# Two attention layers: TensorE's blocks and VectorE's small work in another order, part of it on GpSimd, and matmuls on constants in TensorE's waits

## What was changed

It moves TensorE's blocks between other pairs, so that no pair has two long ones behind it. In layer 0 VectorE makes one float16 part of the maximum where it made three; in layer 1 the three parts are made by GpSimd in five dependent steps. GpSimd also applies the attention's norms and, in layer 0, adds the output bias to X. V's bias is folded into the output bias once at the start (a matmul of it with the output weights), and the 1 of layer 1's sum comes in as a bias of ScalarE's copy. The two additions to X become one. The transposed maxima and the final projection change their PSUM banks with this. And `keep_busy` puts matmuls of two constant tiles, whose outcome nobody reads, into TensorE's stream: 10 and 4 around the routing, 4 ahead of the experts, 12 ahead of layer 1, and in layer 1's slots ahead of the first batch 9 and then 13.

```diff
+        rows[r, 2] = 1.0 if r % KB == DH else 0.0
...
+        def keep_busy(pe, n):
+
+            for _ in range(n):
+                pe.matmul(S2[1][:, 1, 0, :], ones32[:, :], route_c[:, 0:2, :].rearrange("p a n -> p (a n)"), start=True, stop=True)
...
+                    if s == -1 and ly["position"]:
+                        keep_busy(pe, 6 if i == 5 else 1)
...
+                gate = s == B and ly["bias"]
                 pair(0)
                 if ffn and s == B:
                     pe.wait_ge(ly["exp_done"], 8 * B - 1)
                     ffn_start(ffn, -2)
+                if old:
+                    pe.wait_ge(ly["o_copied"], 4 * b - 1)
+                    pv(b - 1, par1, 3)
                 if cur:
-                    if old:
-                        pe.wait_ge(ly["o_copied"], 4 * b - 1)
-                    m_turn(b, par, 1, 1)
+                    if not old:
+                        pe.wait_ge(ly["v_copied"], b + 1)
+                    m_turn(b, par, 1)
+                pair(1)
+                if old:
+                    pe.wait_ge(ly["o_copied"], 4 * b)
+                    o_turn(0)
                 if new:
                     pe.wait_ge(ly["xn_ready"], b + 3)
-                    if older:
-                        pe.wait_ge(ly["x_added"], b - 1)
-                    elif old:
-                        pe.wait_ge(ly["o_copied"], 4 * b - 2)
-                    elif cur:
-                        pe.wait_ge(ly["mT_copied"], 2 * b + 1)
+                    if cur:
+                        pe.wait_ge(ly["mT_copied"], 2 * b + 2)
                     elif nxt:
-                        pe.wait_ge(ly["k_copied"], b + 2)
+                        pe.wait_ge(ly["q_copied"], b + 2)
                     else:
                         pe.wait_ge(ly["k_copied"], 1)
                     for q in range(QT):
                         mm = pe.transpose(M[0][:, q * P:(q + 1) * P], xn[par][:, q, :], eye[:, :])
                     mm.then_inc(ly["xnT_done"], 1)
-                pair(1)
-                if old:
-                    pe.wait_ge(ly["o_copied"], 4 * b - 1)
-                    if cur:
-                        pe.wait_ge(ly["mT_copied"], 2 * b + 2)
-                    pv(b - 1, par1, 3)
+                if gate:
+                    gate_products(pe, 0, 2)
+                pair(2)
...
+                pair(4)
+                if ffn and s == B - 1:
+                    ffn_start(ffn, -3)
+                if nxt and ly["bias"]:
+                    next_m_turn()
                 if cur:
                     if old:
                         pe.wait_ge(ly["aT_copied"], b)
+                    elif ly["bias"]:
+                        pe.wait_ge(ly["ob_made"], 1)
+                    pv(b, par, 0)
+                if nxt and ly["position"]:
+                    next_m_turn()
+                pair(5)
+                if nxt:
+                    pe.wait_ge(ly["mT_copied"], 2 * b + 3)
+                    for k in range(QT):
+                        mm = pe.matmul(M[0][:, k * D:(k + 1) * D], ctxT[par1][:, k * P:(k + 1) * P],
+                                       W["v", ly["index"]][:, :], start=True, stop=True)
+                    mm.then_inc(ly["v_done"], 1)
+                if old:
+                    if cur:
+                        pe.wait_ge(ly["o_copied"], 4 * b + 1)
+                    pe.wait_ge(ly["aT_copied"], b)
+                    for q in range(QT):
+                        mm = pe.matmul(M[1][:, q * D:(q + 1) * D], aT[:, q * P:(q + 1) * P], W["o", ly["index"]][:, :],
+                                       start=True, stop=True)
+                    mm.then_inc(ly["op_done"], 1)
+                pair(6)
+                if cur:
+                    if nxt:
+                        pe.wait_ge(ly["v_copied"], b + 2)
+                    else:
+                        pe.wait_ge(ly["mT_copied"], 2 * b + 2)
+                    pv(b, par, 1)
+                pair(7)
+                if cur:
+                    if old:
+                        pe.wait_ge(ly["x_added"], b)
                     else:
                         pe.wait_ge(ly["o_copied"], 4 * b + 1)
                     pv(b, par, 2)
...
+                act.activation(Osb[par][:, g, :], M[O_BANK[g]][:, 0:S], ACT.Identity,
+                               bias=rows[:, 2:3] if ly["position"] else 0.0).then_inc(ly["o_copied"], 1)
...
 
-            def parts(b, par, half):
-
-                own = nm[par][:, half, :, :, :].rearrange("p q i g -> p (q i) g")
-                part = [mparts[par][:, half, :, :, c, :].rearrange("p q i g -> p (q i) g") for c in range(PARTS)]
-                rest = mr[:, :, :].rearrange("p q (i g) -> p (q i) g", i=HG)
-                base = 6 * b + 3 * half
+            def shift(b, par, half):
+
                 v.wait_ge(ly["max_done"], 16 * b + 8 * half + 8)
-                if not (isinstance(b, int) and b < 2):
+                if b >= 2:
                     v.wait_ge(ly["mT_done"], 2 * b - 3 + half)
-                v.tensor_scalar(part[0], own, 1.0 / MROW, None, ALU.mult).then_inc(ly["own"], 1)
-                v.wait_ge(ly["own"], base + 1)
-                v.scalar_tensor_tensor(rest, own, 1.0 / MROW, part[0], ALU.mult, ALU.subtract).then_inc(ly["own"], 1)
-                v.wait_ge(ly["own"], base + 2)
-                v.tensor_copy(part[1], rest).then_inc(ly["own"], 1)
-                v.wait_ge(ly["own"], base + 3)
-                v.tensor_tensor(part[2], rest, part[1], ALU.subtract).then_inc(ly["m_parts"], 1)
+                v.tensor_scalar(mparts[par][:, half, :, :, 0, :].rearrange("p q i g -> p (q i) g"),
+                                nm[par][:, half, :, :, :].rearrange("p q i g -> p (q i) g"), 1.0 / MROW, None, ALU.mult) \
+                 .then_inc(ly["m_parts"], 1)
...
 
-                if cur:
-                    parts(b, par, 1)
+                if cur and ly["bias"]:
+                    shift(b, par, 1)
...
-                    norm_apply(v, b + 3, xn[1 - par], ly["xrstd"], ly["xn_ready"])
...
-                if old and ly["bias"]:
-                    for q in range(QT):
-                        i = v.tensor_tensor(X[:, (b - 1) * QT + q, :], X[:, (b - 1) * QT + q, :], ob[:, :], ALU.add)
-                    i.then_inc(ly["x_biased"], 1)
-                r(7)
-                if gathering:
-                    v.wait_ge(ly["xnT_done"], b + 2)
-                    norm_apply(v, b + 3, xn[1 - par], ly["xrstd"], ly["xn_ready"])
                 if old:
                     v.wait_ge(ly["op_done"], b)
                     if ly["bias"]:
                         v.wait_ge(ly["x_biased"], b)
-                    for q in range(QT):
-                        x = X[:, (b - 1) * QT + q, :]
-                        i = v.tensor_tensor(x, M[0][:, q * D:(q + 1) * D], x, ALU.add)
-                    i.then_inc(ly["x_added"], 1)
+                    x = X[:, (b - 1) * QT:b * QT, :].rearrange("p q d -> p (q d)")
+                    v.tensor_tensor(x, M[1][:, 0:S], x, ALU.add).then_inc(ly["x_added"], 1)
+                r(7)
...
+            def parts(b, par, half):
+
+                own = nm[par][:, half, :, :, :].rearrange("p q i g -> p (q i) g")
+                part = [mparts[par][:, half, :, :, c, :].rearrange("p q i g -> p (q i) g") for c in range(PARTS)]
+                rest = mr[:, :, :].rearrange("p q (i g) -> p (q i) g", i=HG)
+                base = 8 * b + 4 * half
+                pool.wait_ge(ly["max_done"], 16 * b + 8 * half + 8)
+                if b >= 2:
+                    pool.wait_ge(ly["mT_done"], 2 * b - 3 + half)
+                pool.tensor_scalar(rest, own, 1.0 / MROW, 0.0, ALU.mult, ALU.add).then_inc(ly["own"], 1)
+                pool.wait_ge(ly["own"], base + 1)
+                pool.tensor_copy(part[0], rest).then_inc(ly["own"], 1)
+                pool.wait_ge(ly["own"], base + 2)
+                pool.tensor_tensor(rest, rest, part[0], ALU.subtract).then_inc(ly["own"], 1)
+                pool.wait_ge(ly["own"], base + 3)
+                pool.tensor_copy(part[1], rest).then_inc(ly["own"], 1)
+                pool.wait_ge(ly["own"], base + 4)
+                pool.tensor_tensor(part[2], rest, part[1], ALU.subtract).then_inc(ly["m_parts"], 1)
...
+        def norm_apply_on_gpsimd(pool, ly, b, nxt, par):
+
+            pool.wait_ge(ly["xrstd"], b + 1)
+            if nxt:
+                pool.wait_ge(ly["xnT_done"], b - 1)
+            for q in range(QT):
+                i = pool.tensor_scalar(xn[par][:, q, :], X[:, b * QT + q, :], mv[:, q, 0:1], rstd[:, q:q + 1],
+                                       ALU.subtract, ALU.mult)
+            i.then_inc(ly["xn_ready"], 1)
...
+                if 0 <= s <= 5:
                     norm_root(pool, b + 3, ly["xvar"], ly["xrstd"])
+                    norm_apply_on_gpsimd(pool, ly, b + 3, nxt, 1 - par)
+                if nxt and ly["bias"]:
+                    pool.wait_ge(ly["ob_made"], 1)
```

(153 more changed lines are left out.)

112 lines of the change are left out of this document (49 added, 63 removed).

## The computation

```python
# layer 0
scores = jnp.einsum('bthd,bshd->bhts', wq, wk) / jnp.sqrt(jnp.float32(DH))   # projections with biases
probs = jax.nn.softmax(scores, axis=-1)
...
# layer 1
scores = scores + bias                       # slope of the head times distance of the positions
m = jnp.max(scores, axis=-1, keepdims=True)
e = jnp.exp(scores - m)
attn = e / (1.0 + jnp.sum(e, axis=-1, keepdims=True))
```

## Where the time went without the edit

| | |
|---|---|
| time, median of 3 | 465.37 us (463.16 to 466.32) |
| the profiled execution | 468.65 us, span 466.8 us |
| TensorE matmul busy | 346.8 us (74%) |
| VectorE busy | 344.3 us (74%) |
| ScalarE busy | 269.0 us (58%) |
| GpSimd busy | 89.0 us (19%) |
| chain that ended last | PE 48%, DVE 25%, issue 8%, ACT 8%, DMA 5%, POOL 4% |

### One profiled run, no edit

The page is one execution under the profiler, slowest core; times in us unless marked ns, Lnnn a source line. Parts: engine busy times, 40 slices in busy tenths (PEclk is TensorE's granted clock), DMA queues, the critical chain, the costliest instruction groups (busy, mean ns, idle before and its releaser), DMA issues.

```text
span 466.8 us, 9602 instructions
## 1 busy us (share of the span) xinstructions
PE 346.8 (74%) x3228; PEld 199.4 (43%) x3228; DVE 344.3 (74%) x1058; ACT 269.0 (58%) x473; POOL 89.0 (19%) x117
## 2 busy tenths in 40 slices
PE   1688888888877732999924588888888887787663
PEld 0233333343333531899921223433334333476561
DVE  5798999999986556466525798999999764359764
ACT  2227876777777400555501247777677557547785
POOL 3211110331001002744037510111011000011100
PEclk9999999999999965899985559999999769979996
DMA  6133232312211310454222211211121000000001
GB/s 146 57 104 99 66 110 84 102 32 79 84 53 49 114 34 17 120 148 118 45 53 67 77 32 45 62 45 34 50 64 38 18 5 4 0 1 1 25 22 45
DMA packets 36065, 27.43 MB, mean 59 GB/s; under 512 B 5952, under 2 KB 32064, under 8 KB 36016
## 3 DMA queue, kind: packets, MB, share of 16 engines
q1 hardware_dynamic: 32896, 23.51, 17.7%
q0 software_dynamic: 1248, 2.56, 2.7%
q10 hardware_dynamic: 1872, 0.72, 0.8%
HBM read 14.25 MB, written 4.13 MB: 39 GB/s over the span
## 4 chain that ended last, share of the span: by engine, by line
PE 48%; DVE 25%; issue 8%; ACT 8%; DMA 5%; POOL 4%; SPq 1%; ACTq 0%; DVEq 0%; POOLq 0%
DVE nm L635 14%; PE M L337 11%; PE S L286 8%; PE S L1202 4%; PE M L421 4%; PE S L1183 4%; PE S L1348 3%; POOL Pt L1107 2%; ACT Pt L514 2%; PE M L394 2%; PE M L1364 2%; PE M L464 2%; ACT spike L1410 2%; PE M L415 1%; DMA Pt<-sorted_y,slot 1%
## 5 line engine op out<-in xcount | busy, mean ns | idle before, releaser
L635 DVE TENSOR_REDUCE nm<-S 128x2 f32<-128x512 f32 x256 | 163.5, 685 | 19.2 <-PE S L286 17.9
L514 ACT ACTIVATE Pt<-S 128x1024 f32<-128x1024 f32 x128 | 130.3, 1021 | 63.4 <-PE S L295 62.0
L286 PE MATMUL S<-Kt,Qt 32*128 32x256 f16 x512 | 86.7, 302 | 37.4 <-DVE nm L635 27.9
L295 PE MATMUL S<-Qt,Kt 32*128 32x256 f16 x512 | 76.4, 286 | 0.0
L337 PE MATMUL M<-Pt,Vt 128*32 128x256 f32 x1024 | 72.8, 404 | 2.0 <-issue 1.1
L286 PEld LDWEIGHTS S<-Kt,Qt 32*128 32x128 f16 x512 | 24.0, 95 | 97.5 <-DVE nm L635 71.6
L613 POOL TENSOR_TENSOR rstd<-ve,mhalf 128x2 f32<-128x2 f32 x26 | 18.9, 728 | 216.9 <-DVE ve L601 216.9
L337 PEld LDWEIGHTS M<-Pt,Vt 128*32 128x32 f32 x1024 | 27.8, 113 | 27.7 <-issue 11.8
L1228 ACT ACTIVATE hf<-S,b1c 128x128 f32<-128x128 f32 x92 | 26.0, 372 | 17.6 <-PE S L1183 17.6
L502 ACT ACTIVATE Osb<-M 128x256 f32<-128x256 f32 x64 | 24.5, 383 | 17.7 <-PE M L337 17.7
L1100 POOL DMA_INDIRECT xt<-normed_x,source x23 | 22.4, 973 | 33.7 <-DVE source L1018 17.0
(11 more groups left out here) (166 smaller groups left out, 541.8 us busy)
## 6 DMA issues: line engine op xcount, KB each, us to landing
w_ff<-in_w SPq DMA_DIRECT2D x8, 512.0 KB, 4.0
ctxT<-in_ctxT SPq DMA_DIRECT2D x16, 128.0 KB, 2.7
Pt<-in_mask SPq DMA_DIRECT2D x8, 256.0 KB, 3.0
Qt<-q_hi SPq DMA_DIRECT2D x28, 64.0 KB, 1.9
Kt<-k_hi SPq DMA_DIRECT2D x28, 64.0 KB, 1.9
sorted_y<-ysb SPq DMA_DIRECT2D x23, 64.0 KB, 2.4
Kt<-k_lo SPq DMA_DIRECT2D x16, 64.0 KB, 1.9
Qt<-q_const SPq DMA_DIRECT2D x16, 64.0 KB, 2.1
```

Source lines behind the costliest of these rows:

```text
L286: mm = pe.matmul(S1[h % 2][:, q, :], Qt[b % NBUF][rows_of(h), h // HG, q * P:(q + 1) * P], Kt[b % NBUF][rows_of(h), h // HG, :], start=Tru ...
L295: mm = pe.matmul(S2[pair % 2][:, hh, k, :], Kt[b % NBUF][rows_of(h), h // HG, k * P:(k + 1) * P], Qt[b % NBUF][rows_of(h), h // HG, :], st ...
L514: act.activation(Pt[i // 2][:, 2 * j:2 * j + 2, :].rearrange("p a n -> p (a n)"), S2[i % 2][:, :, :, :].rearrange("p a k n -> p (a k n)"), ...
L635: v.tensor_reduce(nm[par][:, h // 8, :, h % HG, h // HG % 2], S1[h % 2][:, :, :], AX.X, ALU.max, negate=True)\
```

## Forecast, written ahead of the run

The prediction took both attentions to be bound by VectorE and TensorE in lockstep, with TensorE the bound after the change. From 465.4 us it took 18 us for slots and 3 us for constant matmuls: 444 us, range 434 to 456 us.

## Timing with the edit

The edit saved 3.3% of the run time.

The changed kernel takes 449.87 us (median of 10 runs, 448.01 to 451.47) against 465.85 us before (10 runs beside them, 462.19 to 469.56). The ratio is 0.967, with a 95% interval of 0.964 to 0.971. Its profiled execution took 448.06 us, with a span of 446.2 us.

A forecast was written before the change was run, and what follows sets the result against it.

The forecast's parts named there:

- TensorE and VectorE in lockstep: Both attentions: the two engines bind together, VectorE busy 14.9 and 14.7 us a slot, TensorE 13.7 us, each sometimes waiting.
- The bound of 2.3 us a slot: Attention slots: TensorE's 13.7 us doesn't fall and becomes the bound, so at most 2.3 us a slot can be had.
- VectorE's own need: Attention slots: work moved off VectorE, about 2.4 us in layer 1 and 2.2 in layer 0, leaves about 12.5 us.
- The net gain of 3 us from the fills: Routing and layer 1's start: constant matmuls act where the clock is low, gaining 3 us net of their cost.
- the sum: Whole kernel: 465.4 us less 18 us from the attention slots and 3 us from the constant matmuls, giving 444 us.
- GpSimd's queue as the danger: Attention: five dependent GpSimd steps at 0.73 us each, 3.6 us per half, delay the next scores; end about 470 us.
- The slots' gain: Seven full attention slots in each layer: about 14.7 us a slot, 1.3 us less each, 18 us in all.

## Looking back

### Why the prediction was right, and where its sizes were off

**The outcome, and the main cause.** The kernel went from 465.9 to 449.9 us, since four full slots of each attention went from 16.15 and 15.9 us to 13.4 and 13.5 us each, 20.6 us together. The cause is neither the order of TensorE's blocks nor VectorE's load by itself:

| | slot, layer 0 | slot, layer 1 | time |
|---|---|---|---|
| old order, old load | 16.15 us | 15.9 us | 465.1 to 465.9 us |
| old order, lighter VectorE | 15.9 us | 15.7 us | 463.5 us |
| new order, old load put back as idle work | 15.2 us | 15.0 us | 467.1 us (with the longer start of layer 1 below) |
| new order, lighter VectorE | 13.4 us | 13.5 us | 449.9 us |

In the old order the lighter VectorE is worth 0.2 us a slot; in the new one 1.5 to 1.8 us. The new order is worth 0.9 us with the heavy VectorE, 2.2 to 2.5 us with the light one. The two light VectorEs are not quite the same: in the old order it was busy 13.5 and 13.1 us a slot, in the new one 13.0 and 12.7 us. And "new order" here means the whole of TensorE's side, with the PSUM banks that were changed and the operations that were merged; no run takes these apart.

The timelines say why. A slot is bound pair by pair: VectorE reduces two heads in 1.28 us and has a few tenths of small work beside them (13.0 us for 8 pairs in the changed kernel), and TensorE may be two heads ahead at most. Where TensorE has more between two pairs than that, VectorE waits; where it has less, TensorE does. These are TensorE's blocks of the kernel before behind the fourth and the eighth pair of one slot (the timeline; start, duration):

```profile
84.63 1.07 PE L337 MATMUL M<-Pt,Vt 128*32 128x256 f32 x16
85.63 0.71 PE L415 MATMUL M<-wv,ctxT 128*128 128x128 f32 x4
86.52 0.66 PE L421 MATMUL M<-eye,Osb 128*128 128x128 f32 x4 [0.18 <-ACT Osb L502]
...
93.48 0.71 PE L464 MATMUL M<-wo,aT 128*128 128x128 f32 x4
94.13 1.07 PE L337 MATMUL M<-Pt,Vt 128*32 128x256 f32 x16
```

And these of the changed kernel, behind the second to the fourth pair:

```profile
88.99 0.66 PE L374 MATMUL M<-eye,Osb 128*128 128x128 f32 x4
89.48 0.38 PE L409 MATMUL M<-eye,xn 128*128 128x128 f32 x2
...
90.57 0.70 PE L416 MATMUL M<-xnT,wq 128*128 128x256 f32 x2
91.11 0.60 PE L374 MATMUL M<-eye,Osb 128*128 128x128 f32 x4
...
92.25 0.70 PE L429 MATMUL M<-ctxT,wk 128*128 128x256 f32 x2
92.79 0.38 PE L434 MATMUL M<-eye,attn 128*128 128x128 f32 x2
```

Before, 2.5 us stood behind one pair and about 1.6 us behind three others, while the other four had 0.3 to 0.6 us. After, every pair has 0.8 to 1.2 us, which with the scores themselves is about the 1.6 us that VectorE needs for its pair. With the blocks as uneven as before a lighter VectorE only waits more: in the run with the old order and the lighter VectorE its idle time for TensorE's scores was 6.7 us in four slots, and in the kernel before it was 1.9 us.

**"TensorE and VectorE in lockstep" was right,** and so was that evening and lightening together would shorten the slots. The prediction lumped both into one number; it could not have said that either alone is worth nearly nothing or a third.

**The bound of 2.3 us a slot was wrong.** The step that failed is that TensorE's 13.7 us of busy time in a slot of the kernel before would be its need. No matmul was taken out (626 in four slots, before and after), yet TensorE was busy 12.8 us in slots of 13.4 us. In the new order with the old load back on VectorE the same matmuls were busy 13.8 us a slot again. So the busy time of an engine in a lockstep contains some of its waiting. In the kernel before it isn't the scores that were stretched; these are the maxima's scores in four slots of layer 0, before and after (TensorE's busy time comes behind the comma):

```profile
63.30:127.90 64.60, 19.49 (x128) 5.80 (x128) 1.00 0.26 73
...
56.10:109.70 53.60, 19.89 (x128) 6.22 (x128) 1.00 0.35 99
```

(With the load put back they did grow, to 22.3 us.) What differs is how closely the other blocks follow each other. A block whose successor starts at once overlaps with it in the records (above, 0.66 us from 88.99 us, and the next from 89.48 us), one that stands ahead of a wait doesn't, and TensorE was idle for 9.8 us in these four slots before and for 2.2 us after. That this makes up the whole 0.9 us a slot is read from the records and not shown by a run. The gain came to 2.4 to 2.75 us a slot, where I had expected 1.3 us. VectorE's own need was forecast a little too low, 12.5 us against 13.0 and 12.7 us measured; some 0.4 us of it are the stretched operations told at the end.

**The net gain of 3 us from the fills did not come, and most likely had the wrong sign.** On the kernel before they gave a ratio of 1.005 (1.000 to 1.009), and the changed kernel without them took 445.7 us instead of 449.9 us, with intervals that only just touch. They did lift the clock: layer 1's start ran at a mean of 0.76 with them and 0.50 without. But routing and experts take 74.7 us with them and 74.4 us without, although the clock was 0.91 and 0.82, so nothing there hangs on the clock, and in layer 1's start the six in one place delay V's projection by 5.1 us.

**What the sum missed** is layer 1's start, which got 12.9 us longer and ate most of what the larger slots' gain would have added. The parts of the first maxima, on VectorE before, stood on GpSimd behind a norm that waits for the last gather. TensorE waited 12.2 us for them. With that one call moved ahead of the norm the kernel took 441.2 us, 8.7 us less, and layer 1's start got 6.6 us shorter in its trace. Of the other 6 us the fills of that start may hold about 3: without those 13 it took 53.1 us instead of 56.5 us. The rest stays open. The prediction had named GpSimd's queue as the danger, but in the full slots, where its steps take 0.2 us each, not the 0.73 us of its rooting, and layer 1's slot is as short as layer 0's (13.5 and 13.4 us), where GpSimd makes no parts.

**It also missed that the last slots of a layer did not get shorter.** The forecast took 1.3 us from each of seven full slots in both layers, 18 us in all. The first four between output projections gave 11.0 us in layer 0 and 9.6 us in layer 1 (and what lies ahead of them, from the kernel's start and from layer 1's first product with V, another 4.9 and 6.7 us), but from the fifth output projection to the last one layer 0 took 37.8 us, against 36.1 us before, and layer 1 39.2 us, against 37.2 us in the old order with the fills added (41.4 us in the kernel before, with a slow stretch told below). One part of this needs no clock: the last of these intervals in layer 0 took 10.7 us at a granted clock of 1.00 in three of the runs with the new order, and 9.0 us in the old one. Another part is the clock itself, which fell in the midst of full work. From the fifth output projection of layer 0 to the sixth its mean was 1.00 in all three traces with the old order (15.0 to 15.2 us), and 0.84 to 0.88 in all five with the new one (14.5 to 15.0 us, behind four of 13.4 us; 16.1 us with the old load put back). At the same place in layer 1 it was 0.82 to 0.89 in four of those five, and 1.00 in the changed kernel's own trace. So in layer 0 the new order regularly lost there a part of what it had won; why, no run shows.

So the predicted 444 us came near the measured 449.9 us by luck: two errors nearly cancelled. The slots' gain was put much too low (20.6 us came from eight slots alone, where 18 us were forecast for fourteen), and on the other side stood the 12.9 us of layer 1's start, the last slots, and the fills, which returned nothing. Two windows show the clock (the mean granted clock is the third number from the end):

```profile
360.00:380.00 20.00, 17.15 (x158) 7.26 (x162) 14.21 (x36) 10.49 (x15) 0.00 (x0) 0.68 0.06 18
```

This is the kernel before, where one interval of layer 1 took 19.7 us (output projections at 366.6 and 386.3 us); the same one took 15.2 us in the old order with the fills added, and 15.0 us with the lighter VectorE. It happened in one of the three traces with the old order, and made that execution some 4.5 us longer. The changed one:

```profile
109.70:123.10 13.40, 12.25 (x140) 5.13 (x138) 11.38 (x24) 9.62 (x14) 3.26 (x5) 0.89 0.20 56
```

Here the interval of layer 0 took 14.5 us, behind four of 13.4 us.

### What to carry to other kernels

Where two engines hand tiles to each other through a pair of buffers, write down for each hand-over what either has to do until the next one: where one of them has much more than the other, the other waits, and neither engine's total tells it. Nor is the busy time of a waiting engine its need (13.7 us a slot here, 12.8 us once it waited less). Lightening one engine and evening the other may each be worth little and much when they come together (here 1.5% and 6% of a slot, and 17%), so an experiment with only one of them can mislead. And when work moves to another engine's queue, look at the first rounds of the loop as well: what stands ahead of it in that queue there may wait for something that the old engine didn't.

### What the runs showed of the hardware

An operation of VectorE of 0.17 us was at times stretched to between 0.45 and 1.47 us: 11 times in the trace of the changed kernel, 10 times in that of the old order with the lighter VectorE, once in the kernel before. It ended each time within 0.1 us of an operation of GpSimd that it overlapped. In the changed kernel's four slots VectorE's copy L598 has a mean of 562 ns (four of it); its line and GpSimd's at the same moment:

```profile
94.88 0.56 DVE L598 COPY carried_v<-mhalf 128x2 f32<-128x2 f32 x1
...
94.75 0.67 POOL L772 TENSOR_TENSOR k_lo<-kf,k_hi 128x256 f16<-128x256 f32 x1 [1.33 <-ACT k_hi L498]
```

The copy ended at 95.44 us and the other at 95.42 us. In the kernel before it is a step of the parts (L647, 85.99 to 87.02 us) under a GpSimd memset of 86.04 to 86.99 us. This agrees with what the Trainium skill says in "SBUF — State Buffer", section "SBUF: two separate sides": VectorE and GpSimd share a pair of ports, and whichever of them has it keeps it for its whole instruction while the other one blocks; on VectorE's side this holds for operations in a two-port mode, or with two inputs in SBUF against one of GpSimd that reads SBUF. It costs 0.4 us of VectorE's time a slot here, a small price for what was moved to GpSimd.

The clock is harder to place. The page "TensorE: Matmul & The Clock Gate" of the Trainium skill, section "What's actually happening", says that the clock is set by how busy TensorE has recently been. Between the stages the rows agree (0.50 in layer 1's start without fills). Two things do not fit as plainly. In the stretch from 360 to 380 us of the kernel before TensorE was busy for 17.15 of 20 us and its mean clock was 0.68. And in layer 0 the clock fell behind the fifth output projection in every trace of the new order, although TensorE had been busy 96% of the four slots ahead in the changed kernel (90% with the old load put back), and in none of the old order, where it had been busy 85% of them. Why, no run shows.
